# A skipped fallback written as one loop, and more warm-up matmuls before and after the projections

## What was changed

The number of warm-up matmuls at the start goes from 5 to 8. After the last bound matmul, while VectorE makes the last maxima and the comparison, TensorE does two matmuls of 128x512 on the identity, into bank 0 of PSUM. In the fallback, the parts of TensorE and VectorE were three copies (first, looped middle, last batch) of four unrolled groups; they become one loop of 32 over a single group, with semaphores that are raised ahead so that all groups wait alike. The parts of SyncE and GpSimd keep their form. Cut:

```diff
@@
-PROJECT_WARM_UP = 5
+PROJECT_WARM_UP = 8
+BOUND_WARM_UP = 2
...
                 unrolled(B // 2, body)
+                pe.wait_ge(qk_out, 2 * B)
+                for _ in range(BOUND_WARM_UP):
+                    pe.matmul(psum[:, 0], ident[:], qk_all[:, 0, 0, 0:NC], start=True, stop=True)
                 pe.wait_ge(above_out, 1)
                 pe.matmul(b_ps[0:1, 0:1], ones_h[:], above[:], start=True, stop=True).then_inc(above_mm, 1)
 
...
             @block.tensor
             def _(pe):
-                def body(b, first, last):
-                    for g in range(GROUP):
-                        u = g % 2
-                        pe.wait_ge(qk_in, count(b, GROUP * LOADED, (g + 1) * LOADED))
-                        for i in range(TILES):
-                            j, t = divmod(i, NT)
-                            rows = slice(ROWS * j, ROWS * j + D)
-
-                            wait(pe, s_max, count(b, GROUP * TILES, g * TILES + i - 1))
-                            for c in range(CH):
-                                mm = pe.matmul(s_ps[:, i % 2, c * NC:(c + 1) * NC],
-                                               qm[rows, t * P:(t + 1) * P],
-                                               km[rows, c * NC:(c + 1) * NC], start=True, stop=True)
-                            mm.then_inc(s_mm, 1)
-                        pe.wait_ge(s_max, count(b, GROUP * TILES, (g + 1) * TILES))
-
-                        wait(pe, m_split, count(b, GROUP, g))
-                        for t in range(NT):
-                            mm = pe.transpose(t_ps[0:GROUP, t * P:(t + 1) * P], mx[:, u, t, :], ident[:])
-                        mm.then_inc(m_tr, 1)
+                def group(g):
+                    pe.wait_ge(qk_in, count(g, LOADED, LOADED))
+                    for i in range(TILES):
+                        j, t = divmod(i, NT)
+                        rows = slice(ROWS * j, ROWS * j + D)
+                        pe.wait_ge(s_max, count(g, TILES, i - 1 + MAX_LEAD))
+                        for c in range(CH):
+                            mm = pe.matmul(s_ps[:, i % 2, c * NC:(c + 1) * NC],
+                                           qm[rows, t * P:(t + 1) * P],
+                                           km[rows, c * NC:(c + 1) * NC], start=True, stop=True)
+                        mm.then_inc(s_mm, 1)
+                    pe.wait_ge(s_max, count(g, TILES, TILES + MAX_LEAD))
+                    pe.wait_ge(m_split, count(g, 1, SPLIT_LEAD))
+                    for t in range(NT):
+                        mm = pe.transpose(t_ps[0:GROUP, t * P:(t + 1) * P], mx[:, t, :], ident[:])
+                    mm.then_inc(m_tr, 1)
                 with pe.If(pe.value_load(loose[:], min_val=0, max_val=HEADS) > 0):
-                    rounds(pe, B, body)
+                    with pe.Fori(0, GROUPS) as g:
+                        group(g)
 
             @block.vector
             def _(dve):
-                chain = Chain(dve, m_step)
-
-                def body(b, first, last):
-                    chain.begin(b, first)
-                    for g in range(GROUP):
-                        u = g % 2
-                        for i in range(TILES):
-                            j, t = divmod(i, NT)
-                            dve.wait_ge(s_mm, count(b, GROUP * TILES, g * TILES + i + 1))
-                            dve.tensor_reduce(mx[:, u, t, j:j + 1], s_ps[:, i % 2], AX.X,
-                                              ALU.max).then_inc(s_max, 1)
-                        dve.wait_ge(m_tr, count(b, GROUP, g + 1))
-
-                        wait(dve, m_store, count(b, 64, 16 * g))
-                        chain.step(dve.tensor_copy(shift[:, 0], t_ps[0:GROUP]))
-                        chain.step(dve.tensor_tensor(low, t_ps[0:GROUP], shift[:, 0], ALU.subtract))
-                        dve.tensor_copy(shift[:, 1], low).then_inc(m_split, 1)
+                def group(g):
+                    for i in range(TILES):
+                        j, t = divmod(i, NT)
+                        dve.wait_ge(s_mm, count(g, TILES, i + 1))
+                        dve.tensor_reduce(mx[:, t, j:j + 1], s_ps[:, i % 2], AX.X,
+                                          ALU.max).then_inc(s_max, 1)
+                    dve.wait_ge(m_tr, count(g, 1, 1))
+                    dve.tensor_copy(shift[:, 0], t_ps[0:GROUP]).then_inc(m_step, 1)
+                    dve.wait_ge(m_step, count(g, 2, 1))
+                    dve.tensor_tensor(low, t_ps[0:GROUP], shift[:, 0], ALU.subtract).then_inc(m_step, 1)
+                    dve.wait_ge(m_step, count(g, 2, 2))
+                    dve.tensor_copy(shift[:, 1], low).then_inc(m_split, 1)
+                    dve.wait_ge(m_store, count(g, 16, 16))
                 with dve.If(dve.value_load(loose[:], min_val=0, max_val=HEADS) > 0):
                     for u in range(2):
                         dve.wait_ge(shift_stored[u], B // 2 * 16)
                     dve.memset(shift[:].bitcast(F32), 0.0).then_inc(m_zero, 1)
+                    dve.memset(mx[:], 0.0).then_inc(s_max, MAX_LEAD)
+                    dve.memset(low[:, 0:1], 0.0).then_inc(m_split, SPLIT_LEAD)
                     dve.wait_ge(m_zero, 1)
-                    rounds(dve, B, body)
+                    dve.wait_ge(s_max, MAX_LEAD)
+                    dve.wait_ge(m_split, SPLIT_LEAD)
+                    with dve.Fori(0, GROUPS) as g:
+                        group(g)
```

More of the change, by code:

```diff
@@ L432, in seq_postln_moe_kernel @@
         with ExitStack() as ctx:
-            mx = sb("mx", [P, 2, NT, GROUP], ctx=ctx)
+            mx = sb("mx", [P, NT, GROUP], ctx=ctx)
             shift = sb("shift", [GROUP, D, N], F32R, ctx=ctx)
@@ L448, in seq_postln_moe_kernel @@
             LOADED = 2 * GROUP * 16
+            MAX_LEAD, SPLIT_LEAD = 2, 1
             s_ps = psum[:, 0:4, :].rearrange("p (s b) n -> p s (b n)", s=2)
@@ L534, in body @@
                     for g in range(GROUP):
-                        pool.wait_ge(m_split, count(b, GROUP, g + 1))
+                        pool.wait_ge(m_split, count(b, GROUP, g + 1 + SPLIT_LEAD))
                         pool.dma_start(q_rows[bass.ds((b * GROUP + g) * GROUP, GROUP), SHIFT:ROWS, :],
```

## The program it belongs to

```python
# x: (8, 1024, 128) f32, 16 heads of width 8
qkv = einsum('bnc,cd->bnd', x, w_qkv)            # split into q, k, v; q *= 8 ** -0.5
attn = softmax(einsum('bhnd,bhmd->bhnm', q, k), axis=-1)
x = layernorm(x + einsum('bhnm,bhmd->bhnd', attn, v) @ w_proj + b_proj)
# FFN: silu(x @ sw1) * (x @ sw3) @ sw2 shared, plus the top 2 of 8 experts (exact gelu), gated
x = layernorm(x + ffn(x))
```

## Baseline

| what | before |
|---|---|
| median of 3 executions (lowest, highest) | 1295.36 us (1294.71, 1296.05) |
| the profiled execution | 1295.96 us, span 1294.3 us |
| busy in the span: TensorE, ScalarE, VectorE, GpSimd | 1242.8, 1065.1, 470.7, 97.0 us |
| exponentials (L917) | 683, 919.6 us busy, 10.9 us idle before them |
| granted TensorE clock, share of full | 1.00 up to 62 us, 0.50 from 63 to 79.5 us, 1.00 from 79.5 us |
| exponentials that start from 67.62 us and before 79.09 us | 6 |
| skipped fallback: last operation before it, first after it | 61.48 us (L410, VectorE), 66.60 us (L786, GpSimd) |
| chain of waits, start of attention | the first score matmul waits 5.3 us for TensorE's own sequencer, in L432 |

### Profiler output for the unedited kernel

One profiled execution on the slowest core, in us unless ns is written; L12 is line 12 of the kernel. 1 busy time (PEld: TensorE's weight loads), 2 busy tenths in 40 slices (PEclk: granted clock), 3 DMA queues, 4 the chain that ended last, 5 costly groups with the idle time before them and its releaser, 6 DMA issues. The chain is left out here.

```text
span 1294.3 us, 19984 instructions
## 1 busy us (share of the span) xinstructions
PE 1242.8 (96%) x7964; PEld 487.4 (38%) x7964; DVE 470.7 (36%) x1306; ACT 1065.1 (82%) x935; POOL 97.0 (7%) x108
## 2 busy tenths in 40 slices
PE   8789999999999999999999999999998999999997
PEld 5422223323323332233223322332333656666664
DVE  4302003222221432232132323222232687767765
ACT  5589999999999999999999999999997343433332
POOL 1000000000001000000010000000000111111111
PEclk9979999999999999999999999999999999999999
DMA  6615102210402131040123103112201233333330
GB/s 229 193 34 164 53 29 82 82 38 30 135 30 67 50 115 38 29 136 29 46 71 115 38 29 117 48 38 95 66 10 52 87 139 147 116 134 125 147 138 25
DMA packets 48385, 108.25 MB, mean 84 GB/s; under 512 B 7456, under 2 KB 26784, under 8 KB 46240
## 3 DMA queue, kind: packets, MB, share of 16 engines
q1 hardware_dynamic: 47136, 102.72, 23.7%
q10 hardware_dynamic: 1152, 4.19, 1.0%
HBM read 73.08 MB, written 33.82 MB: 83 GB/s over the span
## 5 line engine op out<-in xcount | busy, mean ns | idle before, releaser
L917 ACT ACTIVATE p_sb<-psum 128x1536 f32<-128x1536 f32 (+1 forms) x683 | 919.6, 1624 | 10.9 <-PE psum L824 10.9
L841 PE MATMUL psum<-p_sb,v_w 128*32 128x512 f32 x4096 | 548.1, 607 | 0.1
L824 PE MATMUL psum<-q_sb,k_sb 32*128 32x512 f32 x2048 | 345.3, 498 | 30.7 <-ACT p_sb L917 23.5
L824 PEld LDWEIGHTS psum<-q_sb,k_sb 32*128 32x128 f32 x2048 | 128.9, 182 | 500.0 <-ACT p_sb L917 484.2
L1059 PE MATMUL psum<-parts,w_hi 128*128 128x512 f32 x384 | 179.7, 549 | 2.0 <-PEq L710 2.0
L1141 ACT ACTIVATE act_h<-psum 128x512 f32<-128x512 f32 x128 | 76.5, 597 | 122.0 <-PE psum L1059 120.3
L946 DVE COPY o_sb<-psum 128x512 f32<-128x512 f32 x64 | 44.3, 692 | 362.4 <-PE psum L841 362.4
L1081 PE MATMUL psum<-act_h,e 128*128 128x512 f32 x256 | 130.9, 594 | 1.0 <-DVE act_h L1167 0.8
L841 PEld LDWEIGHTS psum<-p_sb,v_w 128*32 128x32 f32 x4096 | 80.7, 108 | 127.4 <-issue 126.4
L1059 PEld LDWEIGHTS psum<-parts,w_hi 128*128 128x128 f32 x384 | 71.9, 191 | 72.8 <-issue 66.8
L949 DVE RECIPROCAL r_sb<-psum 128x16 f32<-128x16 f32 x64 | 16.5, 258 | 219.5 <-PE psum L849 219.5
(11 more groups left out here) (101 smaller groups left out, 707.5 us busy)
## 6 DMA issues: line engine op xcount, KB each, us to landing
q_sb<-q_rows SPq DMA_DIRECT2D x32, 512.0 KB, 3.4
qk_all<-comb_rows SPq DMA_DIRECT2D x8, 2048.0 KB, 6.9
q_rows<-parts SPq DMA_DIRECT2D x24, 512.0 KB, 5.1
k_rows<-parts SPq DMA_DIRECT2D x24, 512.0 KB, 5.1
k_sb<-k_rows SPq DMA_DIRECT2D x128, 96.0 KB
q_sb<-comb_rows SPq DMA_DIRECT2D x8, 1024.0 KB, 4.3
k_sb<-comb_rows SPq DMA_DIRECT2D x8, 1024.0 KB, 6.6
x_sb<-in_xT ACTq DMA_DIRECT2D x8, 512.0 KB, 5.8
```

The costliest lines, as they stand in the source:

```text
L824: mm = pe.matmul(psum[:, i % (2 * TRIPLE)], k_sb[rows, u, t * P:(t + 1) * P].bitcast(F32R), q_sb[rows, u, c * NC:(c + 1) * NC].bitcast(F32 ...
L841: mm = pe.matmul(psum[32 * j:32 * j + 32, 6 + o % 2], v_w[:, u, t, j, :], p_sb[:, (first_unit + j) % P_RING, :], start=(t == 0), stop=(t = ...
L917: act.activation(p_sb[:, at:at + len(units), :], psum[:, bank:bank + len(units), :], ACT.Exp).then_inc(exps, 1)
```

## On the chip

The kernel needs nearly the same time, 0.36% less.

| | before | after |
|---|---|---|
| median of 7 executions each | 1294.71 us (1292.89 to 1297.58) | 1290.93 us (1288.66 to 1292.62) |
| profiled execution, span | 1294.3 us | 1290.8 us |

The ratio of after to before is 0.9964, with a 95% interval of 0.9949 to 0.9979: faster by 3.8 us in the medians, and by 2.7 to 6.6 us by the interval. The seven executions of after lie in two groups, 1288.7 to 1289.8 and 1290.9 to 1292.6, and those of before spread over 4.7 us, so the size of the gain is known less well than its sign. It was measured once more in the experiments, and came out smaller.

What follows compares the result with a forecast made beforehand. Waits hold the first score matmul 5.3 us; then ScalarE's exponentials leave almost nothing idle, so what is won before them is won at the end. 1295.4 - 1.2 - 1.0 - 1.0 + 0.2 = 1292.4 us, range 1287.5 to 1295.6.

Steps and rivals of the forecast that it cites:

- the start: Before the projections: eight warm-up matmuls instead of five close TensorE's idle gap, full speed comes sooner; 1.2 us, after the delay.
- the shorter skip: Between last small matmul and first score matmul: shorter TensorE and VectorE code brings the branch's target sooner; 1.0 us, zero possible.
- a clock that might stay up: Ahead of attention: two bound warm-ups might keep the clock from falling; 30% chance, 1.0 us on average.
- 0.2 us of delay: After the last bound matmul: the two bound warm-ups delay the last small matmul by about 0.2 us.
- expected delay of 0.3 us: At the start: eight warm-ups end near 5.55 us, 0.3 us late for the projections.
- the 30% case: Around the start of attention: the clock is kept at full speed; given 30%, as it probably falls anyway, only later.

## Afterwards

### Why the forecast of 1292.4 us held, and which of its terms did not

The forecast was 1292.4 us from 1295.4: 1.2 us from the start, 1.0 us from the shorter skip, 1.0 us on average from a clock that might stay up, less 0.2 us of delay. The time was 1290.93 us in the first seven executions, and 1291.36 in the median of all nineteen (the second twelve alone gained 2.75 us in the medians over the before beside them, ratio 0.9984). A fit of all 143 executions, with one additive term for each part and a level for each of the three sets of executions that were taken together, gives 1.6 us for the start, 1.1 for the shorter skipped code and 0.2 for the two bound warm-ups (the matmuls behind the last bound matmul), each with an interval of about 0.8 us to either side: 2.9 us together, against the 3.0 forecast. That the sum comes out so near is partly luck: the clock's 1.0 us was not there, the start gave 0.4 us more than said, and the 0.2 us of delay did not come.

**The start is the largest cause of the gain.** With the 8 warm-up matmuls alone the kernel took 1293.46 us beside 1295.00, ratio 0.9988 (0.9978 to 0.9998); with the start alone put back to 5 in the changed kernel, 1293.83 us. Over all runs the start is worth 1.6 us, with an interval of about 0.8 to 2.4. The reason given held: the five warm-ups ended at 4.05 us, TensorE was idle until 5.27, and the projections then took 0.83 us a record (6.65 us for 8). With eight the gap is 0.34 us in the changed kernel, and the projections take 0.46 us a record from the first (3.70 us for 8). One profile of each could mislead here: the 8 records took 5.29 to 6.65 us in the four profiled executions with 5 warm-ups, and 3.70 us in three of the four with 8, but 4.42 in the one without bound warm-ups. Estimated from the distances between the records' weight loads (0.85 us at half speed, 0.43 at full), full speed came at about 8.6 to 11.2 us with 5, and with 8 at 6.7 us in that one and before the projections in the others. Whether the closed gap or the longer row of warm-ups does it was not separated. In the four profiled executions with 8, the value matmuls of the first batch start 2.0 us sooner on average (9.06 against 11.07), and the last small matmul of the projections 1.0 us sooner (59.49 against 60.48), though within either four it lies up to 2.8 us apart. The expected delay of 0.3 us did not come: the projections start at 5.20 to 5.49 us with eight warm-ups and at 5.24 to 5.50 with five. Eight warm-ups took 3.78 us, not 4.0, where full speed had not come before their end, and 3.43 to 3.59 us where it had. By the Trainium skill, "TensorE: Matmul & The Clock Gate", Part 1 on the clock gate, an idle TensorE is throttled by default and activity releases it; the trace agrees, with 6.65 us for the first 8 records before and 3.70 after.

**The shorter skip: right in direction, smaller in the trace than said.** The term was 1.0 us for branching around shorter code on TensorE and VectorE. The idle stretch between the last small matmul and the first score matmul was 5.48 us on average in the three profiled executions with the old code, and 5.08 in the five with the loop, 0.4 us less; without one of 4.31 us the five become 5.28, and the difference 0.2. In time the loop is worth 1.1 us, with an interval of about 0.3 to 1.9; with the loop alone the ratio was 0.9992 (0.9977 to 1.0007), which does not show it, so it rests on all runs together. Where the other 0.7 us would lie stays open. So does what holds the remaining 5 us. The parts of SyncE and GpSimd kept their length, and no kernel with them changed was tried. SyncE also waits for the last store, but that can hold little of it: the DMA engines go quiet, but for small transfers, about 0.9 us after the last small matmul in all eight profiles, and the first score matmul follows 3.6 to 5.1 us later.

**The clock: the term that failed.** The step gave 30% to the bound warm-ups keeping the clock up until attention, for 1.0 us on average. In none of the four profiled executions with them did it stay up. The half-clock stretch was 10.2 us in all four, against 10.2 to 17.1 without, and the mean granted clock was higher (0.9926 against 0.9916 with everything else equal). But what they add is clock in the idle time of the skip, where it is worth nothing. What counts is when full speed is back after the first score matmul: 9.0 us with them and 9.1 without, on average; from the first score matmul to the first copy of the output it was 19.48 us in the mean of either four. The one profile of before, with 12.7 and 20.9 us, lifts the means without them; the other three have 7.9 and 19.0, so these traces show no help from the bound warm-ups, and cannot exclude a small harm. Without the two matmuls the changed kernel took 1291.38 us, with them 1291.60; alone they gave a ratio of 1.0 (0.9988 to 1.0012); the fit gives 0.2 us of gain, within 0.8 either way. So the 30% case was not seen, and nothing stood behind the 1.0 us. The delay of 0.2 us did not come either: the last small matmul followed the comparison by the same 0.2 us, as the warm-ups ended just when it was ready.

**What the two profiles alone would have misled to.** They differ by 3.5 us: 1.5 from the projections, 0.3 from the skip, 1.8 from a full speed that came back 8.1 us after the first score matmul instead of 12.7, and 0.1 given back later. The 1.8 us were most likely an unlucky execution of before and not the change, though before was profiled only once: in the seven other profiled executions, three of them without bound warm-ups, full speed was back after 7.7 to 9.9 us. The later it was back, the later came the first copy of the output, in all eight: from 7.7 and 18.9 us behind the first score matmul to 12.7 and 20.9. The same page of the Trainium skill says, in Part 1, that the window in which activity is watched is free-running and does not start anew with the kernel. The traces are in line with this, without showing its cause: the whole change, profiled twice, had its clock fall at 62.84 and at 65.92 us, and get back 8.1 and 9.9 us after the first score matmul. Executions of one kernel lie up to 9 us apart (with the loop alone, 1289.4 to 1298.6), the longer ones mostly with the lower mean clock; how much of that spread is the clock's stays open.

### What to carry to other kernels

Here warm-up matmuls paid at the start, where real matmuls stand right behind them almost without a gap, and not ahead of an idle stretch of 5 us, in which the clock fell anyway. Judge them by when full speed is back after the work resumes, not by the granted clock's mean or the length of the half-clock stretch, since part of that lies in idle time. Where executions of one kernel spread over several microseconds, one trace of each of two kernels cannot price a part of 1 us: change one part at a time, and take a dozen executions of each.

### What the runs showed that was not expected

- The clock column is 1.00 from the span's start in every trace, although the first 8 projection records took 6.65 us in the kernel before and 3.70 us in the one after. There the speed has to be read from the matmuls.
- The clock also fell inside the projections in four of the eight profiled executions. In the changed kernel TensorE waited 2.6 us for x, until 37.9 us, and the clock was at half from 38.94 to 42.36 (windows of 1 us; busy time of TensorE, its weight loads, VectorE, ScalarE and GpSimd, then the clock, the DMA share and GB/s):

```profile
38.00:39.00 1.00, 1.00 (x3) 0.52 (x4) 0.00 (x0) 0.00 (x0) 0.00 (x0) 0.97 1.03 414
39.00:40.00 1.00, 1.00 (x4) 0.25 (x2) 0.00 (x0) 0.00 (x0) 0.00 (x0) 0.50 1.03 422
...
42.00:43.00 1.00, 1.00 (x3) 0.47 (x2) 1.00 (x2) 0.00 (x0) 0.00 (x0) 0.82 0.57 229
```

  Both profiles of the whole change have this; the kernel before has not. It may be part of why 2.7 us at the first value matmul became 1.5 at the last one.
- All compute engines are without work for 3.9 to 5.4 us at the skipped block, with either length of the skipped code, and TensorE for 4.3 to 5.7 us, in all eight profiled executions.
